# The last feed-forward layer over four chunks, begun with batch 0 projected in the second attention's tail

## The diff under test

The second attention gets the same treatment as the first. `long_attention` is called with `next_stage`, so that `Early` projects batch 0 in the attention's tail, adds it to x, normalises it and turns it into the first half of `xT_ending`, and the weights of the last layer are loaded during the attention. Behind the attention comes one stage, `stage_ending`, in place of four. It routes batch 0, projects batch 1, does the base products of chunk 0 meanwhile, and then runs the feed-forward over the four chunks; between the steps of the first six hidden blocks it takes the statistics of batch 1, normalises, turns, routes and picks for it. The routing works on eight tiles at a time. The earlier copy of the same layer, after the recurrence, keeps its stages; the table `spread` that it builds is kept for the ending.

```diff
--- before.py
+++ after.py
+class Lora:
+    F = FF_BLOCKS
+    ALL = CHUNKS * FF_BLOCKS
...
+    def side(self, n):
+        return self.shared.small_ps if n % 2 else self.shared.banks[:, 5, :]
+    def wait_side(self, pe, item):
+        n = len(self.filled)
+        self.filled.append(item)
+        if n >= 2:
+            pe.wait_ge(self.side_used.sem, self.side_used.at(n - 1))
+        return self.side(n)
+    def logits(self, pe, h):
+        bank = self.wait_side(pe, ("logits", h))
+        for c in (2 * h, 2 * h + 1):
+            self.norm.wait_xT(pe, c)
+        for j in range(ROUTE_TILES):
+            at = (h * ROUTE_TILES + j) * P
+            last = pe.matmul(bank[:, j * EXPERTS:(j + 1) * EXPERTS], self.xT[:, at:at + P],
+                             field(self.weights, W_LORA, "a_gate")[:, P:P + EXPERTS], start=True, stop=True)
+        last.then_inc(self.side_ready.sem, 1)
+    def low(self, pe, c):
+        self.norm.wait_xT(pe, c)
+        self.shared.wait_empty(pe, ("low", c))
+        pe.matmul(self.shared.turn_ps[:, :], field(self.weights, W_LORA, "a_gate")[:, 0:P],
+                  self.xT[:, c * CW:(c + 1) * CW], start=True, stop=True).then_inc(self.shared.turn_filled.sem, 1)
+    def exp(self, act, h):
+        act.wait_ge(self.top_ready.sem, self.top_ready.at(h + 1))
+        act.activation(self.scores[:, h, :, :], self.scores[:, h, :, :], ACT.Exp).then_inc(self.exp_ready.sem, 1)
+    def turn_picks(self, pe, h):
+        pe.wait_ge(self.picked.sem, self.picked.at(h + 1))
+        self.shared.wait_empty(pe, ("picks", h))
+        for i in range(2):
+            last = pe.transpose(self.picks_ps()[:, i * P:(i + 1) * P], self.moves[:, h, i, :],
+                                field(self.core.masks, MASKS, "ident"))
+        last.then_inc(self.shared.turn_filled.sem, 1)
+    def copy_picks(self, act, h):
+        self.shared.wait_filled(act, ("picks", h))
+        act.copy(self.picksT[:, h, :, :].rearrange("p i n -> p (i n)"),
+                 self.picks_ps()).then_inc(self.shared.turn_copied.sem, 1)
...
+    def route_scores(self, dve, h):
+        then = self.after(dve, [h * self.ROUTE_STEPS])
+        wide = [P, ROUTE_TILES, EXPERTS]
+        scores, top = self.scores[:, h, :, :], self.top[:, :]
+        bank = self.wait_side_ready(dve, ("logits", h))
+        n = len(self.read)
+        logits = bank[:, 0:ROUTE_TILES * EXPERTS].rearrange("p (t e) -> p t e", e=EXPERTS)
+        dve.tensor_tensor(scores, logits, field(self.weights, W_LORA, "gate_b")[:, None, :].to_broadcast(wide),
+                          ALU.add).then_inc(self.side_used.sem, 1)
+        dve.wait_ge(self.side_used.sem, self.side_used.at(n))
+        then(dve.tensor_reduce(top, scores, AX.X, ALU.max))
+        dve.tensor_tensor(scores, scores, top[:, :, None].to_broadcast(wide), ALU.subtract).then_inc(self.top_ready.sem, 1)
+    def route_picks(self, dve, h):
+        n = [h * self.ROUTE_STEPS + 1]
+        then = self.after(dve, n)
+        scores, top = self.scores[:, h, :, :], self.top[:, :]
+        dve.wait_ge(self.exp_ready.sem, self.exp_ready.at(h + 1))
+        then(dve.tensor_reduce(top, scores, AX.X, ALU.add))
+        then(dve.reciprocal(top, top))
+        then(dve.tensor_tensor(scores, scores, top[:, :, None].to_broadcast([P, ROUTE_TILES, EXPERTS]), ALU.mult))
+        top_two_of_half(dve, self.route_step, n[0], scores, field(self.core.const, CONST, "rank"), self.picks,
+                        self.best, (self.left[:, :, :], self.equal[:, :, :], self.rank_of[:, :]))
+        first = self.picks[:, 0, :, :].rearrange("p t e -> p (t e)")
+        dve.tensor_copy(self.moves[:, h, 0, :], first)
+        dve.tensor_tensor(self.moves[:, h, 1, :], self.picks[:, 1, :, :].rearrange("p t e -> p (t e)"), first,
+                          ALU.subtract).then_inc(self.picked.sem, 1)
+        dve.tensor_tensor(self.gate[:, h, :], self.best[:, 0, :], self.best[:, 1, :],
+                          ALU.add).then_inc(self.gate_ready.sem, 1)
+    def choose(self, pe, c, i):
+        h, half = divmod(c, 2)
+        pe.wait_ge(self.shared.turn_copied.sem, self.shared.copied_at["picks", h])
+        bank = self.wait_side(pe, ("choose", c, i))
+        rows = ROUTE_TILES * EXPERTS
+        for j in range(CHUNK):
+            at = (half * CHUNK + j) * P
+            last = pe.matmul(bank[:, j * P:(j + 1) * P], self.spread[0:rows, at:at + P], self.picksT[:, h, i, :],
+                             start=True, stop=True)
+        last.then_inc(self.side_ready.sem, 1)
+    def multiply(self, dve, c, i):
+        bank = self.wait_side_ready(dve, ("choose", c, i))
+        dve.wait_ge(self.shared.turn_copied.sem, self.shared.copied_at["low", c])
+        if c >= 2:
+            dve.wait_ge(self.second_ready.sem, self.second_ready.at((c - 1) * self.F))
+        dve.tensor_tensor(self.chosen[:, c % 2, i, :], bank[:, :], self.lowT[:, c * CW:(c + 1) * CW],
+                          ALU.mult).then_inc(self.side_used.sem, 1)
+    def up_base(self, pe, n):
+        c, m = divmod(n, self.F)
+        if n >= self.F:
+            pe.wait_ge(self.second_relu.sem, self.second_relu.at(n - self.F + 1))
+        if m == 0:
+            self.norm.wait_xT(pe, c)
+        pe.matmul(self.shared.banks[:, m, :], field(self.weights, W_LORA, "wi")[:, m * P:(m + 1) * P],
+                  self.xT[:, c * CW:(c + 1) * CW], start=True, stop=False)
+    def up_first(self, pe, n):
+        c, m = divmod(n, self.F)
+        if n >= self.F:
+            self.up_base(pe, n)
+        if m == 0:
+            self.wait_chosen(pe, c, 0)
+        pe.matmul(self.shared.banks[:, m, :], field(self.weights, W_LORA, "b")[:, m * P:(m + 1) * P],
+                  self.chosen[:, c % 2, 0, :], start=False, stop=True).then_inc(self.first_ready.sem, 1)
+    def up_second(self, pe, n):
+        c, m = divmod(n, self.F)
+        pe.wait_ge(self.first_relu.sem, self.first_relu.at(n + 1))
+        if m == 0:
+            self.wait_chosen(pe, c, 1)
+        pe.matmul(self.shared.banks[:, m, :], field(self.weights, W_LORA, "b")[:, m * P:(m + 1) * P],
+                  self.chosen[:, c % 2, 1, :], start=False, stop=True,
+                  skip_group_check=True).then_inc(self.second_ready.sem, 1)
...
+    def sum_of(self, dve, n):
+        dve.wait_ge(self.second_relu.sem, self.second_relu.at(n + 1))
+        if n >= 2:
+            dve.wait_ge(self.out_ready.sem, self.out_ready.at(n - 1))
+        dve.tensor_tensor(self.both[:, n % 2, :], self.relu[:, n % 2, 0, :], self.relu[:, n % 2, 1, :],
+                          ALU.add).then_inc(self.sum_ready.sem, 1)
+    def add(self, dve, c):
+        h, j0 = divmod(c * CHUNK, ROUTE_TILES)
+        dve.wait_ge(self.gate_ready.sem, self.gate_ready.at(h + 1))
+        dve.wait_ge(self.out_ready.sem, self.out_ready.at((c + 1) * self.F))
+        for j in range(CHUNK):
+            xt = self.core.x[:, c * CHUNK + j, :]
+            last = dve.scalar_tensor_tensor(xt, self.shared.banks[:, 4, j * P:(j + 1) * P],
+                                            self.gate[:, h, j0 + j:j0 + j + 1], xt, ALU.mult, ALU.add)
+        last.then_inc(self.added.sem, 1)
+def stage_ending(core, shared, lora, norm, projection, loaded, out):
+    nc = core.nc
+    F, ALL = lora.F, lora.ALL
+    stored = core.counted("x_stored", 16 * CHUNKS)
+    with nc.Block() as block:
+        @block.tensor
+        def _(pe):
+            pe.wait_ge(*loaded)
+            lora.logits(pe, 0)
+            projection.turn(pe, 0)
+            lora.up_base(pe, 0)
+            projection.turn(pe, 1)
+            lora.up_base(pe, 1)
+            lora.low(pe, 0)
+            projection.product(pe, 0)
+            lora.up_base(pe, 2)
+            lora.up_base(pe, 3)
+            projection.product(pe, 1)
+            lora.low(pe, 1)
+            lora.turn_picks(pe, 0)
+            pe.wait_ge(projection.added.sem, projection.added.at(HALVES))
+            lora.choose(pe, 0, 0)
+            lora.choose(pe, 0, 1)
+            lora.up_first(pe, 0)
+            lora.up_first(pe, 1)
+            lora.up_second(pe, 0)
+            for n in range(ALL):
+                c, m = divmod(n, F)
+                if c != 1 and m in (0, 2) and c + 1 < CHUNKS:
+                    lora.choose(pe, c + 1, m // 2)
+                if n + 2 < ALL:
+                    lora.up_first(pe, n + 2)
+                if n == 2:
+                    norm.turn(pe, 3)
+                if n + 1 < ALL:
+                    lora.up_second(pe, n + 1)
+                if n == 5:
+                    lora.turn_picks(pe, 1)
+                lora.down(pe, n)
+                if n == 1:
+                    norm.turn(pe, 2)
+                if n == 2:
+                    lora.logits(pe, 1)
+                if n in (3, 4):
+                    lora.low(pe, n - 1)
+                if n == 5:
+                    lora.choose(pe, 2, 0)
+                    lora.choose(pe, 2, 1)
+        @block.scalar
+        def _(act):
```

(203 more changed lines are left out.)

## The computation

```python
# seventh layer: attention with 16 heads of 8 and a bias by distance
att = jax.nn.softmax(causal(q @ k.T / sqrt(8) + slopes * rel), axis=-1)
x = x + (att @ v) @ w_proj.T          # q, k, v from layernorm(x)

# eighth layer, on h = layernorm(x): E, R, TOP_K = 8, 16, 2; D_FF = 512
logits = h @ gate_w.T + gate_b
top_v, top_i = jax.lax.top_k(softmax(logits), 2)
val_sum = top_v.sum(axis=-1)
for e in range(8):
    gate = (top_i == e).sum(axis=-1) * val_sum
    inter = h @ wi.T + bi + (h @ lora_A[e].T) @ lora_B[e].T
    x = x + gate[..., None] * (relu(inter) @ wo.T + bo)
```

## Where the time went without the edit

| what | before |
|---|---|
| time, median of 3 runs (lowest to highest) | 1094.46 us (1094.26 to 1095.47) |
| profiled execution: its own time | 1092.56 us |
| span in the profile | 1090.9 us |
| PE busy over the span | 931.0 us (85%) |
| DVE busy | 702.8 us (64%) |
| ACT busy | 588.6 us (54%) |

### Its profile

How to read it: one execution, slowest core, us unless ns; L and a number is a source line. 1 busy time by engine, 2 the same in 40 slices (tenths; PEclk the granted TensorE clock), 3 DMA queues, 4 the chain that set the end, 5 groups by cost and what they waited for, 6 DMA issues and landing times. The chain is left out here.

```text
span 1090.9 us, 18267 instructions
## 1 busy us (share of the span) xinstructions
PE 931.0 (85%) x6696; PEld 476.5 (44%) x6696; DVE 702.8 (64%) x1535; ACT 588.6 (54%) x1117; POOL 182.2 (17%) x410
## 2 busy tenths in 40 slices
PE   3416999999989999899999769974799999995998
PEld 2212333333337775556776354542333333323554
DVE  4978899999525645657465553354889999615332
ACT  1221677888766664224766423333368788882232
POOL 0130233222210022301000100003023222220000
PEclk9655799999999999989999869987589999998899
DMA  4023113100011000000000000016111110001000
GB/s 100 24 94 88 32 32 99 50 3 3 1 35 74 1 1 1 0 1 2 1 1 1 1 35 1 0 32 182 41 31 49 31 32 2 3 2 35 1 20 19
DMA packets 22429, 31.58 MB, mean 29 GB/s; under 512 B 5808, under 2 KB 14384, under 8 KB 22064
## 3 DMA queue, kind: packets, MB, share of 16 engines
q1 hardware_dynamic: 22344, 30.46, 9.6%
HBM read 22.71 MB, written 7.34 MB: 28 GB/s over the span
## 5 line engine op out<-in xcount | busy, mean ns | idle before, releaser
L1360 ACT ACTIVATE probs<-score_ps 128x512 f32<-128x512 f32 (+2 forms) x640 | 311.5, 569 | 83.0 <-PE score_ps L1214 80.5
L1287 DVE TENSOR_REDUCE negmax<-side_ps 128x2 f32<-128x1024 f32 (+3 forms) x256 | 286.1, 1169 | 28.3 <-PE side_ps L1179 27.6
L1214 PE MATMUL score_ps<-q_stack,k_stack 54*128 54x512 bf16 (+3 forms) x768 | 166.4, 345 | 6.5 <-ACT probs L1360 3.4
L1237 PE MATMUL sums_ps<-probs,v_tok 128*9 128x512 f32 (+3 forms) x1536 | 161.5, 499 | 1.4 <-ACT sums L1350 1.2
L1179 PE MATMUL side_ps<-k_stack,q_stack 54*128 54x512 bf16 (+3 forms) x768 | 138.3, 368 | 8.4 <-DVE negmax L1287 7.6
L2389 PEld LDWEIGHTS banks<-w_moe,square 128*128 128x128 f32 x768 | 100.4, 191 | 46.5 <-issue 41.4
L2438 DVE SCALAR_TENSOR_TENSOR x<-banks,share,x 128x128 f32<-128x128 f32 x256 | 71.9, 344 | 74.9 <-PE banks L2389 74.1
L1398 POOL TENSOR_SCALAR_AFFINE_SELECT probs<-probs 128x512 f32<-128x512 f32 (+1 forms) x120 | 78.1, 668 | 159.5 <-ACT probs L1360 151.4
L2389 PE MATMUL banks<-w_moe,square 128*128 128x128 f32 x768 | 101.7, 275 | 0.8 <-DVE x L2438 0.4
L2374 PE MATMUL banks<-xT_first,w_moe 128*128 128x512 f32 x192 | 99.7, 604 | 0.0
L1214 PEld LDWEIGHTS score_ps<-q_stack,k_stack 54*128 54x128 bf16 x768 | 54.3, 96 | 90.0 <-ACT probs L1360 68.5
(11 more groups left out here) (243 smaller groups left out, 1211.8 us busy)
## 6 DMA issues: line engine op xcount, KB each, us to landing
parts_rot<-parts SPq DMA_DIRECT2D x4, 768.0 KB, 3.7
q_stack<-rows SPq DMA_DIRECT2D x192, 2.0 KB
parts_ali<-parts SPq DMA_DIRECT2D x4, 768.0 KB, 6.0
w_pair<-w_pair SPq DMA_DIRECT2D x1, 2561.0 KB, 9.2
w_lora<-w_lora SPq DMA_DIRECT2D x2, 906.0 KB, 4.5
w_moe<-w_moe SPq DMA_DIRECT2D x1, 1540.0 KB, 7.1
q_stack<-parts_rot SPq DMA_DIRECT2D x16, 96.0 KB
k_stack<-parts_rot SPq DMA_DIRECT2D x16, 96.0 KB
```

The source lines that it names most:

```text
L1214: last = pe.matmul(score_slot(m)[:, at:at + b - a], k_stack[own(s), first + kt * P:first + (kt + 1) * P], q_stack[own(s), first + a:first ...
L1237: last = pe.matmul(sums_ps[j * SLOT:j * SLOT + DH + 1, a - half * CW:b - half * CW], v_tok[:, g * GROUP + j, kt, :], probs[:, (g * N + i) ...
L1287: last = dve.tensor_reduce(negmax[:, :, pair, first:first + step * (len(segments) - 1) + 1:step], bank[:, :, 0:len(segments) * n_keys * P] ...
L1360: act.activation(probs[:, u % PROBS_RING, j, 0:w], score_slot(m)[:, 0:w], ACT.Exp).then_inc(exp_done.sem, 1)
```

## Forecast, written ahead of the run

ScalarE's exponentials were taken to bind the attention tail, a serial stretch to follow, and TensorE to bind the feed-forward. The terms -20, -3.4, +7, +5 and +4 summed to -7.4, so 1087 us, between 1080 and 1092 8 times in 10.

## On the chip

The kernel now needs 1.0% less time.

| what | before | after |
|---|---|---|
| time, median | 1094.97 us (4 runs, 1094.26 to 1095.97) | 1084.06 us (4 runs, 1082.03 to 1084.32) |
| ratio after to before | | 0.9895, 95% interval 0.9882 to 0.9909 |
| profiled execution: its own time | 1092.56 us | 1084.32 us |
| span in the profile | 1090.9 us | 1081.9 us |
| PE / DVE / ACT busy | 931.0 / 702.8 / 588.6 us | 930.4 / 707.5 / 584.8 us |

The change makes the kernel 10.9 us faster. The busy times hardly move: the same work is done, at other moments.

The account below looks back on a forecast made before the run.

Parts of the forecast that it names:

- The serial stretch, "36 becomes 16, -20": Between the attention's last VectorE division and the first feed-forward product needing the routing: 36 us becomes 16, -20 us.
- The attention's tail "+4": Attention tail: some 5 us more of TensorE and one more ScalarE copy, mostly but not all hidden: +4 us.
- TensorE's added work in the loop "+7": Feed-forward loop: eight transposes, eight tiles of logits, two low-rank products and a turn of picks enter TensorE: +7 us.
- the stalls behind VectorE "+5": Feed-forward loop: batch 1's statistics and picks chain delay sums beyond their 3.5 us slot; chunk 2 waits: +5 us.
- Four base products done in the gaps, "-3.4": Ahead of the first product needing the routing: four base products are done in the serial stretch's gaps: -3.4 us.

## Review

### Why the prediction was right, and where a term was off

The time was forecast at 1087 us and measured at 1084.06. The cause is the one that was named: a serial stretch of 36.22 us between the last division of the attention and the first product that needs the routing shrank to 15.50 us, because the projection and normalisation of batch 0 moved into the attention's tail, and the normalisation and routing of batch 1 between the hidden blocks of the feed-forward. With batch 0's steps alone put back behind the attention the kernel took 1094.51 us, with batch 1's alone put ahead of the feed-forward 1094.84, both level with the kernel before (ratios 0.9999 and 1.0003), and with both put back 1109.04. The last of them still has one stage in place of four, so joining the stages is not what gained: joined and split by batch but serial, the kernel is 14 us slower than before, and laying both halves under other work gives back 25.

A part of this the prediction didn't name: the clock. In the kernel before TensorE waited 7.01 us in that stretch, and its granted clock was 0.50 from 1002 to 1018 us. The logits of 16 tiles took 6.97 us there; the same tiles took 1.92 and 1.85 us in the kernel after, at a clock of 1.00. By these rows some 3 of the 20.7 us that the stretch lost are clock and not overlap; that is an estimate, and no run parts the two.

Term by term:

- The serial stretch, "36 becomes 16, -20": measured 36.22 to 15.50, -20.7. The total is right, in part by luck. The logits of eight tiles were put at 3.5 us and took 1.92. The routing chain behind them was put at 5.5 to 6 and took 7.7 (from 997.00 to 1004.72), 2.96 of it VectorE's wait for an exponential that stood behind two copies in ScalarE's order. The two errors cancel.
- The attention's tail "+4": measured 42.47 to 46.53, +4.06. The size is right, its reason isn't. The prediction called ScalarE the bound and took most of TensorE's 5 us of added work as hidden. Over the whole tail of the kernel before TensorE was busy for 38.22 of the 42.47 us and ScalarE for 33.13. In the tail of after TensorE's busy time is 4.59 us higher and its idle time no higher. The slots of the early turns and products add to 1.18 + 2.09 + 1.18 = 4.45 us (between 951.62 and 953.12, 955.00 and 957.40, 965.86 and 968.55, less what stands between), so they were paid nearly in full. What was hidden is the work and the waits of VectorE and GpSimd: the same steps standing alone took 13.75 us. That TensorE sets the tail's length is argued from these durations; no run changed it alone.
- TensorE's added work in the loop "+7" and the stalls behind VectorE "+5": this is the step that failed. With all of batch 1's normalising and routing left out the loop was 4.92 us shorter and the kernel 5.6 us faster, for both terms together. The logits had been sized from a row at a low clock (half of 6.97 us, at a granted clock of 0.50), and inside the loop, at a clock of 1.00, the same eight tiles take a slot of 1.71. And the chain of picks delays a sum without delaying TensorE. In the timeline of after:

```profile
1037.36 0.16 DVE L3022 TENSOR_TENSOR lora_gate<-lora_best 128x8 f32<-128x8 f32 x1
1037.55 0.69 DVE L3109 TENSOR_TENSOR both<-lora_relu 128x512 f32<-128x512 f32 x1
```

```profile
1040.03 1.02 PE L3070 MATMUL banks<-chosen,w_ending 128*128 128x512 f32 x2
1040.98 0.30 PE L2979 MATMUL turn_ps<-masks,moves 128*64 128x128 bf16 x2
1041.21 1.16 PE L3086 MATMUL banks<-w_ending,both 128*128 128x128 f32 x8
```

  The sum is done at 1038.24, and the product that reads it (L3086) starts at 1041.21: a base product, two expert products and the turn of the picks stand ahead of it in TensorE's order, so the sum had some 3 us to spare. The prediction compared VectorE's time with the 3.5 us slot and left that reserve out.
- Four base products done in the gaps, "-3.4": too large. Only three of them stood behind the mark in the kernel before (the other began at 1023.17, ahead of it), which makes it -2.6. Then the first three expert products of after took 4.47 us, from 1010.28 to 1014.75, for what takes 2.58 at full clock (six passes of 0.43): 1.9 us lost to a granted clock of 0.50. With the four products moved into the loop the kernel took 1085.08 us, 1.0 more than after by the medians and 0.75 by the trace. The intervals overlap and the clock fell in other places there, so this doesn't settle what the products are worth.

The loop was forecast at 8.6 us longer (-3.4 + 7 + 5) and became 5.4 longer. That is most of the 3.5 us by which the forecast gain of 7.4 fell short of the 10.9. Two errors of opposite sign stand behind it: batch 1 was put at 12 and cost 4.92; all else in the loop was put at -3.4 and came to +0.5, of which -2.6 are the three base products and +1.9 the low clock. The remaining 1.2 no run separates.

The Trainium skill (Perfetto Trace Analysis, section Identifying the Most-Contended Engine) calls matmul busy share a poor measure of how close TensorE is to its limit. The trace agrees: from 1012 to 1014 us TensorE was busy 2.00 of 2 us both in the kernel after, at a granted clock of 0.50, and in the kernel with the four base products moved into the loop, at 1.00.

The Trainium skill (TensorE: Matmul & The Clock Gate, section What's actually happening) has TensorE's clock fall to half when the engine has been idle. The trace agrees in the kernel before, after a wait of 7.01 us, and where batch 1 stands ahead of the loop: after a wait of 3.91 us the 16 logits passes took 3.55 us, against 1.85 in the loop of after.

### What to carry to other kernels

When a pipeline has a serial stretch before a loop that is bound by one engine, cut the data by batch: one half can go under the stage ahead, the other under the loop. Splitting has a price: with both halves serial the kernel was 14 us slower than before, and undoing either half alone lost the whole gain of 11 us. So judge such a change with both in. A wait taken out of a serial stretch can be worth more than its length, as the passes behind it also ran at half clock here. Size the work that goes into a full engine's loop by rows at the clock of that loop, and its stalls by how much the loop's own order lets the consumer wait (3 us here), not by the length of a slot.

### What the runs showed of the hardware that wasn't expected

The granted clock of TensorE fell to 0.50 for 3 to 7 us also where the engine had been idle only in small pieces. In after it fell at 997 and at 1011 us, behind 2 us in which TensorE was busy for 0.92 (994 to 996) and for 0.88 (1008 to 1010); the kernel without batch 1's work shows both dips in the same places. In the attention's tail it fell at 972 with batch 0 behind the attention, behind 2 us with 1.23 busy, and at 977 with the base products in the loop, where it had been busy for 1.44 us from 974 to 976. The kernels before and after have the same thin place in the tail (1.44 of 2 us busy at 970 to 972, and 1.47 at 976 to 978) and kept a clock of 1.00. So each dip followed idle time, but not all such idle time brought a dip, and what decides it no run here shows. The dips lengthened their stretches by 1.9 to 2.5 us, as much as a small change is worth.

Full work didn't bring the clock back at once. In the kernel before TensorE was busy for the whole of 1009 to 1018 us, first with the logits passes of eight columns, at a granted clock of 0.50 throughout.
